# Normalising attention probabilities on GpSimd: a per-row scalar operand instead of a broadcast tensor operand

## The edit

The multiplication keeps its place, its output and its waits. Its second factor, one value for each row, is no longer given as a second tensor that repeats the value along the row, but as a per-row scalar operand.

```diff
             def normalise(j, i):
                 o, w = i * (i + 1) // 2 * P, (i + 1) * P
                 pool.wait_ge(s_rec, pl.at("s", 1))
-                nc.gpsimd.tensor_tensor(pr[:, j % 2, o:o + w], pr[:, j % 2, o:o + w],
-                                        rsm[:, j % 2, i:i + 1].broadcast_to([P, w]), ALU.mult).then_inc(p_norm, 1)
+                nc.gpsimd.tensor_scalar(pr[:, j % 2, o:o + w], pr[:, j % 2, o:o + w], rsm[:, j % 2, i:i + 1], None,
+                                        ALU.mult).then_inc(p_norm, 1)
                 pl.done("score")
```

## The computation

```python
scores = jnp.einsum('bhqd,bhkd->bhqk', q, k) * scale
scores = jnp.where(causal[None, None], jnp.float32(-1000000000.0), scores)
probs = jax.nn.softmax(scores, axis=-1)
ctx = jnp.einsum('bhqk,bhkd->bhqd', probs, values)
ctx = ctx.transpose(0, 2, 1, 3).reshape(b, s, NH * HD)
return ctx @ W_o + b_o
```

## Where the time went without the edit

| What | Before |
|---|---|
| Median of three runs | 2360.08 us (2357.8 to 2364.37) |
| Profiled execution, its own time | 2363.19 us |
| Its span | 2361.3 us |
| Mean granted TensorE clock | 0.978 of full speed |
| TensorE matmul busy | 2209.1 us (94%) |
| VectorE busy | 1641.7 us (70%) |
| ScalarE busy | 921.0 us (39%) |
| GpSimd busy | 872.8 us (37%) |
| Shares of the chain that ended last | PE 54%, DVE 26%, ACT 11%, DMA 4%, issue 3%, POOL 2% |

### Its profile

One profiled execution on the slowest core, in us unless ns is written; L12 is line 12 of the kernel. 1 busy time (PEld: TensorE's weight loads), 2 busy tenths in 40 slices (PEclk: granted clock), 3 DMA queues, 4 the chain that ended last, 5 costly groups with the idle time before them and its releaser, 6 DMA issues.

```text
span 2361.3 us, 36698 instructions
## 1 busy us (share of the span) xinstructions
PE 2209.1 (94%) x12834; PEld 1868.1 (79%) x12834; DVE 1641.7 (70%) x5531; ACT 921.0 (39%) x2286; POOL 872.8 (37%) x1174
## 2 busy tenths in 40 slices
PE   5879999999999999999999999999999999899987
PEld 1258888888878888788888887788887888788876
DVE  3348776777776776677867777777767778777763
ACT  2225443344533444244434445244442444344441
POOL 2124343344344332443433442443424434444412
PEclk8889999999999999999999999999999999999997
DMA  8961222422233221322233222332222322332212
GB/s 323 376 199 42 76 77 103 141 93 77 84 128 97 83 77 68 123 97 77 83 119 135 77 77 95 117 104 77 77 100 102 99 93 83 143 90 83 82 60 104
DMA packets 80134, 256.26 MB, mean 109 GB/s; under 512 B 10096, under 2 KB 10256, under 8 KB 77904
## 3 DMA queue, kind: packets, MB, share of 16 engines
q1 hardware_dynamic: 76368, 242.00, 29.4%
q0 software_dynamic: 3584, 11.91, 1.4%
HBM read 222.81 MB, written 31.08 MB: 108 GB/s over the span
## 4 chain that ended last, share of the span: by engine, by line
PE 54%; DVE 26%; ACT 11%; DMA 4%; issue 3%; POOL 2%; POOLq 0%; DVEq 0%; SPq 0%
PE mb L483 11%; PE mb L485 11%; PE mb L484 11%; DVE pT L1229 4%; DVE sk L1212 4%; ACT pr L909 3%; PE sk L483 3%; PE sk L484 3%; PE sk L485 3%; DVE nb L1215 3%; PE mb L582 2%; PE mb L555 2%; DMA acc<-in_wmod 2%; PE sk L570 2%; PE sk L571 2%
## 5 line engine op out<-in xcount | busy, mean ns | idle before, releaser
L1689 POOL TENSOR_TENSOR pr<-pr,rsm 128x128 f32<-128x128 f32 (+3 forms) x512 | 371.0, 726 | 1034.4 <-DVE rsm L1223 1032.7
L909 ACT ACTIVATE pr<-sk,nb 128x128 f32<-128x128 f32 (+3 forms) x512 | 270.7, 529 | 491.2 <-DVE nb L1215 488.6
L916 ACT ACTIVATE pT<-mb 128x128 fp32r<-128x128 f32 (+3 forms) x512 | 213.8, 435 | 148.2 <-PE mb L582 138.3
L1229 DVE TENSOR_TENSOR pT<-mb,pT 128x128 fp32r<-128x128 f32 (+3 forms) x512 | 237.5, 483 | 23.9 <-ACT pT L916 18.9
L1212 DVE CUSTOM_DVE_ANT_0 sk<-sk,cst 128x128 f32<-128x128 f32 (+3 forms) x512 | 250.6, 489 | 0.7
L1682 POOL TENSOR_TENSOR rr<-rr 128x256 f32<-128x256 f32 x256 | 192.2, 751 | 139.6 <-DVE rr L1180 136.6
L582 PE MATMUL mb<-cst,pr 128*128 128x128 f32 x1280 | 219.2, 279 | 15.7 <-DVE q L1143 9.5
L876 ACT ACTIVATE qa<-mb,qbg 128x512 fp32r<-128x512 f32 x128 | 87.8, 686 | 343.1 <-PE mb L485 188.6
L483 PE MATMUL mb<-wvo,cxT 128*128 128x512 f32 x512 | 211.6, 413 | 8.7 <-DVE acc L1243 4.8
L485 PE MATMUL mb<-wvo,cxT 128*128 128x512 f32 x512 | 202.3, 395 | 0.0
L484 PE MATMUL mb<-wvo,cxT 128*128 128x512 f32 x512 | 202.1, 395 | 0.0
(11 more groups left out here) (211 smaller groups left out, 5858.9 us busy)
## 6 DMA issues: line engine op xcount, KB each, us to landing
wvo<-wvo_d SPq DMA_DIRECT2D x33, 2048.0 KB, 7.9
wp<-wp_d SPq DMA_DIRECT2D x130, 384.0 KB, 3.1
wr<-wr_d SPq DMA_DIRECT2D x33, 780.0 KB, 4.2
xn<-in_x SPq DMA_DIRECT2D x16, 1024.0 KB, 9.1
pT<-base_d SPq DMA_DIRECT2D x8, 2048.0 KB, 7.5
rr<-in_heads_w SPq DMA_DIRECT2D x16, 576.5 KB, 8.1
cxT<-ff_d SPq DMA_DIRECT2D x8, 1056.0 KB, 10.1
wvo_d<-cxT SPq DMA_DIRECT2D x16, 512.0 KB, 8.4
```

The lines of the kernel that those rows point to most:

```text
L909: nc.scalar.activation(pr[:, j % 2, o:o + w], sk[i][:, 0:w], ACT.Exp, bias=nb[:, j % 2, i:i + 1], scale=-1.0, accum_out=sm[:, j % 2, i:i + ...
L916: nc.scalar.activation(pTv[:, HI, 0:i + 1, i * P:(i + 1) * P], mb[pl.slot("m")][:, 0:w].rearrange("p (k n) -> p k n", n=P), ACT.Copy).then ...
L1229: nc.vector.tensor_tensor(pTv[:, LO, at[0], at[1]], mb[pl.slot("m")][:, 0:w].rearrange("p (k n) -> p k n", n=P), pTv[:, HI, at[0], at[1]], ...
L1689: nc.gpsimd.tensor_tensor(pr[:, j % 2, o:o + w], pr[:, j % 2, o:o + w], rsm[:, j % 2, i:i + 1].broadcast_to([P, w]), ALU.mult).then_inc(p_ ...
```

## Expected

It took the kernel for a relay between TensorE, ScalarE, VectorE and GpSimd, with the normalisation mostly off the path. Shorter normalisations were to give back 24 x 0.46 = 11 us, so 2350 us, range 2328 to 2372.

## On the chip

The kernel needs nearly the same time, 0.49% more.

The changed kernel takes 2371.92 us (median of five runs, 2370.81 to 2373.6) against 2360.08 us: a ratio of 1.0049 with a 95% interval of 1.0034 to 1.0064, so 11.8 us slower. The time before, too, is the median of five runs, not of three. The profiled execution took 2371.8 us of span, 10.5 us more than before. TensorE's granted clock was 0.982 in it and 0.978 before, so the clock is not what made it slower. Both kernels run the same instructions in the same order on every engine; only the multiplication has another form.

A forecast was written before the change was run, and what follows sets the result against it.

The forecast's parts named there:

- the part by columns halves, since one value is read per element and not two: GpSimd's normalisation: without a second streamed operand a mean near 0.46 us, some 135 us less GpSimd work.
- The other side: Per-row form slower on GpSimd, at twice 0.73 us: 4 us more per stretch, near 2440 us; chance of slower 0.19.
- 24 stretches: Three head groups in each of eight batches, where GpSimd also makes rotary sums: 0.46 us back in each, 11 us.
- that direct part: Transposes reading the normalisation's output waited for it three times, 1.5 us; removing those waits is worth no more.
- The first: In the 24 stretches, the rotary transposes waited 20.1 us for GpSimd's rotary sums in 15 places.
- The second effect: In the 24 stretches, VectorE's bias step took 0.68 us instead of 0.22 us while a rotary sum ran beside it.

The follow-up runs named there:

- a form that was never held up: VectorE's bias step with one streamed operand and two per-row scalars in place of two streamed operands, put into the changed kernel: 2385.04 us.
- its twin with two operands: The kernel before, with its two-operand normalisation, and VectorE's bias step rewritten with one streamed operand and two per-row scalars: 2364.01 us.

## Afterwards

### Why the prediction was wrong

The main cause: the per-row scalar form of the multiplication is slower on GpSimd than the form with two tensor operands, 1092 ns against 726 ns on average and 1583 against 1054 ns for 512 columns. GpSimd has room for most of the 186.5 us that this adds. What reaches the end is 0.47 us in each of the 24 head groups with rotary sums (from the VectorE copy that opens a group to the next such copy the median went from 56.58 to 57.05 us), by estimate 11.3 of the 11.8 us measured. Of the 0.47 us, 0.18 us are a wait of TensorE for head 0's normalised tile at the start of the group; the rest is net of two bias steps of VectorE in head 3 that GpSimd's rotary sums, now later, hold up (0.14 and 0.22 us) and a last one that is held up less (0.07 us back). With the two-operand form put back for head 0 alone a group took 56.86 us and the kernel 2367.12 us, for heads 2 and 3 alone 56.74 and 2365.19 us.

- **The step that failed: "the part by columns halves, since one value is read per element and not two".** The prediction estimated 0.29 us for 128 columns and 0.61 us for 512; the trace has 0.61 and 1.58 us. The fixed part, which it left at 0.19 us, became 0.28 us. No row of the kernel before held a GpSimd operation with a per-row scalar, so the number rested on a picture of streams alone. The Trainium skill, in "GPSIMD Engine Reference", section "Engine selection", says of elementwise work on GpSimd that two-input operations are about twice as slow as on VectorE and that one-input ones run at roughly line rate. By that the form with one streamed input would be the faster; in this trace it costs 325 ns for each 128 columns, the form with two 217 ns. Why it is slower, no run shows.
- **The other side was named and mis-sized.** The prediction gave a slower per-row form as its strongest rival: at twice the time, six normalisations in each of 24 stretches add 4 us each, with no slack, and end near 2440 us. By its own terms that sum is 24 x 4 = 96 us, near 2456 us. The form was 1.5 times as long, and there was slack: the eight normalisations of heads 2 and 3, which stand before, between and behind the rotary sums of a group, took on average 0.37 us more each, 2.9 us, of which 0.28 us stayed. That 2371.92 us still lies just inside the stated range of 2328 to 2372 us is luck; no term of the sum led there.
- **What bounds the kernel was read rightly.** The prediction said that GpSimd mostly waits at the normalisation and is not waited for: GpSimd still idles 894.9 us ahead of it, and the transposes of the normalised tiles wait for it directly 4.5 us in all. But it took that direct part as no more than the 1.5 us of the waits before, which is what a faster form could give back, and did not price a slower one: the transposes that open a group had no slack to speak of, and 0.32 us more on one tile of head 0 gave 0.31 us of idle weight loading and 0.18 us of a group's length.
- **The 24 stretches were the right place.** The forecast was 24 x 0.46 = 11 us back; it became 24 x 0.47 us lost. That the two sizes are alike is chance. The prediction named two effects there. The first, that TensorE's transposes of the rotary sums wait for late sums, was the wrong one: this wait rose from 20.1 to 53.1 us, but with the last sum of a group put ahead of a normalisation it fell by 17.5 us and the kernel by only 2.75 us (2371.92 to 2369.17 us), about what a shorter last bias step explains. TensorE makes that time up: its following transposes waited 9.5 us for VectorE before and not at all after, and the product that comes next waits for the low part of the keys, which VectorE writes, 9.0 us in 24 places in either kernel. The second effect, a bias step held up by a rotary sum, is what carries the cost of heads 2 and 3: the steps of head 3 took 1.49 us in place of 1.19 us. With the bias step in a form that was never held up, a group lost nothing over heads 2 and 3: from the last bias step of head 1 to the next group it took 32.32 us with either form of the normalisation.
- **Fewer stalls, and yet slower.** Over the run the 512 bias steps took 128.7 us after and 134.2 us before. The one stall that vanished (0.68 us on head 2) had cost nothing, as VectorE then waited for ScalarE; those that grew sit on head 3, where ScalarE waits for the bias. And the bias step is not the only place: with the form that was never held up, the kernel with the per-row normalisation took 2385.04 us, 21.0 us above its twin with two operands, since the two copies that open a group were held up instead (0.45 and 0.63 us in place of 0.17 and 0.16 us) and ScalarE waited for them.

### What to carry to other kernels

Take the cost of an instruction form from a row of that form on that engine; fewer operands did not mean a shorter operation on GpSimd here. When an engine beside the path gets slower, ask which steps of its neighbours now run beside it, and follow the lateness from step to step through one period: the largest new wait in the table (here 33 us) may be caught up, while 0.3 us on the relay of short steps stays. When a changed kernel keeps a loss that a theory said would go, look where in the period it comes in before the theory is dropped: here it had moved from the bias step to the copies that open a group.

### What was not expected of the hardware

- GpSimd multiplied 128 x 512 values by a per-row scalar in 1583 ns and by a repeated column as a second operand in 1054 ns.
- VectorE's one-column bias step with two streamed operands (0.22 us) was held up beside GpSimd's two-operand operations until they ended: beside the two-operand multiplication alone all 24 were longer, 0.38 us on average. Beside the per-row form alone none of 96 was: 47 of them started with 0.27 us or more of it left, and all of these took 0.22 us and ended first. The Trainium skill, in "SBUF — State Buffer", section "SBUF: two separate sides", says that a VectorE operation with two SBUF inputs and a GpSimd operation that reads SBUF exclude each other for the whole instruction. The rows on the two-operand operations agree; those 47 do not, although the per-row form reads SBUF. All 96 started 0.5 us or more after the multiplication did, so what happens in its first part they do not show.
- The plain copy of 16 columns that opens a group was held up in that first part: it started 0.14 to 0.20 us after a per-row multiplication of 384 columns, took 0.47 us against 0.17 us alone, and ended well before it. In the group shown 1703.87 + 0.47 is 1704.3, while that multiplication started at 1703.72 and such a one takes 1.25 us. In all 24 places the copy ended 0.61 to 0.65 us after the multiplication's start.
- An addition of a per-row scalar in place of that copy was held up as well (0.46 us), while the bias step with two per-row scalars on one column took 0.27 us in all 512 places, alone and beside GpSimd.
